# Eight transposes change places with the next two score matmuls in an attention kernel

## The chip, the cores and the metric

The kernel runs on all 8 cores of one Trainium2 chip. Each core runs the same program on its own data, and there is no exchange between cores. The metric is the device time of the slowest core, in microseconds (us). Before the change it is 3066.5 us, the median of 3 runs (3065.61 to 3288.79).

## The reference

```python
# x: (4, 4096, 2048) f32, viewed by attention as 4 sequences of 4096 tokens, 16 heads of 128
xq, xk, xv = (x @ wq.T), (x @ wk.T), (x @ wv.T)            # per head: 128 columns
scores = einsum('bqhd,bkhd->bhqk', xq, xk)                 # no scaling
probs  = softmax(scores, axis=-1)
x = layernorm(x + einsum('bhqk,bkhd->bqhd', probs, xv) @ wo.T)
# then a routed low-rank layer: 8 experts of rank 64, the best one per token
h = einsum('nd,erd->ner', x, A); y = einsum('ner,eor->neo', h, B) / 64
x = layernorm(x + y[best expert] * its softmax weight)
```

A core holds 2048 query tokens of one sequence and all 4096 keys of it.

## The kernel before, in words

A core goes through 16 heads, one pass each. Its attention work is cut into 1024 **turns**, 64 to a head: turn s of a head takes one block of 128 queries against 1024 of the 4096 keys, so four turns make a block of 128 queries (a row R) and 16 turns make a group G of 512 queries. Each turn runs through these steps, on different engines and in different turns of the program:

1. TensorE, `scores(s)`: two matmuls of 128x512 into one half of `psS` (line 336). It waits for the exponent of turn s-2 (line 334), which frees that half.
2. VectorE, `maximum(s)`: the row maximum of the 1024 scores (line 620).
3. ScalarE, `exponent(s)`: exp with that maximum, into the buffer of probabilities (line 509). After the fourth turn of a row, `factors` (line 516) on ScalarE and `gains` (lines 631 to 637) on VectorE work out the four scales that join the four maxima.
4. VectorE, `rescale`: multiplies each chunk of probabilities by its scale (line 644), two chunks in a turn.
5. TensorE, `turned(i)`: eight 128x128 transposes turn chunk i into `psQ` (line 350). `psQ` is a single buffer, so it waits until chunk i-1 has been copied out (lines 345 to 348).
6. `place(i)`: copies `psQ` to SBUF. VectorE does it for every fourth chunk (line 651, i a multiple of 4), ScalarE for the other three (line 500). On either engine it stands ahead of the maximum or the exponent of turn i+11.
7. TensorE, `values(G, ...)`: 32 matmuls of a group with the turned probabilities (line 363), two or three in a turn. They run 27 turns behind the scores, and one turn in 16 (turn 11 of each 16) has none.

Between the steps of attention TensorE works out the keys, queries and values of the next head: `project` (line 324) has 320 matmuls of 128x512 and 8 jobs of four transposes in a head (line 319), spread over its 64 turns, so 5 matmuls in a turn and 6 in every eighth. The results lie in the two halves of `psP`, and ScalarE copies them out in the turn after the one in which a job ends, behind `place` and ahead of `exponent` (lines 488 to 493). A job waits until the half it writes has been copied out (line 316).

The order of each engine's instructions is the order in which the Python code writes them. There is no scheduler. The order on TensorE in a turn is the loop of lines 390 to 401. The last head's pass, turns 960 to 1023, has no next head to project (but for one job of transposes), so a turn there holds two score matmuls, two matmuls of `values` and eight transposes. From turn 1013 on the output projection (`out_project`, line 381) fills the turns with six matmuls each, and after the last score the turns go on for 27 more without scores.

GpSimd issues the loads of activations and weights, each behind a semaphore that the projections raise, and SyncE the stores.

Of the kernel before, what the change touches and what calls it, by code (L numbers as in the profile page):

```python
# [26 lines left out]
def build_nc():  # L27
# [99 lines left out]
    NSTEP = 64 * H  # L127
    NRB = 16 * H
    NG = 4 * H
    TLAG = 10  # L130
# [33 lines left out]
    def turn_units(s):  # L164
        hp = s // 64 + 1
        n = len(units[hp])
        if hp == H:
            return units[hp] if s % 64 == 6 else []
        return [units[hp][u] for u in range(n) if u * 64 // n == s % 64]
# [32 lines left out]
    def evac_count(i):  # L202
        return (3 * (i // 4) + i % 4, i // 4 + 1)
# [4 lines left out]
    with nc.Block() as block:  # L208
# [89 lines left out]
        def _(eng):  # L298
            def project(p, k):
                kind, hp, t = jobs[p]  # L300
                bank = psP[:, bank_of[p] * 512:(bank_of[p] + 1) * 512]
                if k == 0:
                    if p == 0:
                        eng.wait_ge(sW0, 16)
                    if p == 1:
                        eng.wait_ge(sW[0], 16)
                    if hp >= 1 and (kind, t) == ("K", 0):
                        eng.wait_ge(sW[hp % 2], 16 * (hp // 2 + 1))
                    if kind == "K":
                        eng.wait_ge(sX[t % 2], x_count(hp, t))  # L310
                    if kind == "T":
                        if p == job_no[("T", 0, 0)]:
                            eng.wait_ge(sLd, 16)
                        eng.wait_ge(sPE, job_no[("V", hp, t)] + 1)
                    if prev_user[p] >= 0:
                        eng.wait_ge(sPE, prev_user[p] + 1)
                if kind == "T":
                    for j in range(4):
                        mm = eng.transpose(bank.bitcast(BF16)[:, j * 128:(j + 1) * 128],  # L319
                                           VT[t % 2][:, j * 128:(j + 1) * 128], identb[:, :])  # L320
                    mm.then_inc(sPJ, 1)
                    return
                m = "KQV".index(kind)
                mm = eng.matmul(bank, WB[hp % 2][:, m * 2048 + k * 128:m * 2048 + (k + 1) * 128],  # L324
                                XB[t % 2][:, k * 512:(k + 1) * 512], start=(k == 0), stop=(k == 15))
                if k == 15:
                    mm.then_inc(sPJ, 1)

            def scores(s):
                h, r, c = s // 64, (s % 64) // 4, s % 4  # L330
                if s % 64 == 0:
                    eng.wait_ge(sPE, job_no[("K", h, 7)] + 1)
                if s >= 2:
                    eng.wait_ge(sE, s - 1)
                for j in range(2):
                    mm = eng.matmul(psS[:, (s % 2) * 1024 + j * 512:(s % 2) * 1024 + (j + 1) * 512],  # L336
                                    QB[h % 2][:, r * 128:(r + 1) * 128],
                                    KB[h % 2][:, c * 1024 + j * 512:c * 1024 + (j + 1) * 512],
                                    start=True, stop=True)
                mm.then_inc(sS, 1)  # L340

            def turned(i):
                R, c = i // 4, i % 4
                eng.wait_ge(sRS, i + 1)
                if i >= 1:
                    acts, dves = evac_count(i - 1)
                    eng.wait_ge(sTA, acts)
                    eng.wait_ge(sTD, dves)
                for w in range(8):
                    mm = eng.transpose(psQ[:, w * 128:(w + 1) * 128],  # L350
                                       PB[R % 4][:, c * 1024 + w * 128:c * 1024 + (w + 1) * 128], identb[:, :])
                mm.then_inc(sTP, 1)

            def values(G, first, last):
                if first == 0:
                    eng.wait_ge(sTA, 12 * (G + 1))
                    eng.wait_ge(sTD, 4 * (G + 1))
                    if G % 4 == 0:
                        eng.wait_ge(sPE, job_no[("T", G // 4, 7)] + 1)
                    if G >= 1:  # L360
                        eng.wait_ge(sO, G)
                for kt in range(first, last):
                    mm = eng.matmul(psO[:, :],  # L363
                                    VB[(G // 4) % 2][:, kt * 128:(kt + 1) * 128],
                                    PT[G % 2][:, kt * 512:(kt + 1) * 512],
                                    start=(kt == 0), stop=(kt == 31))
                if last == 32:
                    mm.then_inc(sAV, 1)

            def out_project(n, dc):  # L370
                i, g = n // 4, n % 4
                if dc == 0:
                    if n == 0:
                        eng.wait_ge(sPE, len(jobs))
                    if i == 0:
                        eng.wait_ge(sWO[g], 16)
                    if n % 16 == 0:
                        eng.wait_ge(sAO[i // 4], 16)
                    if n > 1:
                        eng.wait_ge(sR1, n - 1)  # L380
                mm = eng.matmul(psD[:, (n % 2) * 512:(n % 2 + 1) * 512],  # L381
                                AO[i // 4][:, dc * 512 + (i % 4) * 128:dc * 512 + (i % 4 + 1) * 128],
                                WO[:, g * 8192 + dc * 512:g * 8192 + (dc + 1) * 512],
                                start=(dc == 0), stop=(dc == 15))
                if dc == 15:
                    mm.then_inc(sOP, 1)
# [3 lines left out]
            for s in range(NSTEP + VLAG):  # L390
                if s < NSTEP:
                    scores(s)
                    for p, k in turn_units(s):
                        project(p, k)
                for q in range(ORATE * (s - OFIRST), min(ORATE * (s - OFIRST + 1), 16 * NIN)) if s >= OFIRST else ():
                    out_project(q // 16, q % 16)
                u = s - VLAG
                if u >= 0 and AV_FIRST[u % 16] < AV_FIRST[u % 16 + 1]:
                    values(u // 16, AV_FIRST[u % 16], AV_FIRST[u % 16 + 1])
                if 0 <= s - TLAG < NSTEP:  # L400
                    turned(s - TLAG)

            eng.wait_ge(sE, NSTEP)

# [434 lines left out]
```

## Time and profile before

| | before |
|---|---|
| time of the profiled execution | 3065.71 us |
| its span (slowest core) | 3064.2 us |
| spans of the 8 cores | 3051.4 to 3064.2 us |
| PE (matmul) busy | 2867.6 us, 94% |
| DVE busy | 2194.0 us, 72% |
| ACT busy | 2104.7 us, 69% |
| mean granted TensorE clock, this core | 0.987 |
| chain that ended last | PE 83%, DMA 5%, DVE 5%, issue 4%, ACT 3% |

The page gives the busy share of each engine also in 40 slices of the span. This is TensorE's row and the clock's. A digit is a tenth, and 9 is 90% or more:

```profile
PE   5589999999999999999999999999999996899996
PEclk9899999999999999999999999999999999999997
```

The first three slices are the first head's projections and the start of attention. Slices 4 to 33 are the passes of heads with a projection beside them. The slice with a 6 is the last pass, and what follows is the output projection and the expert layer.

In the rows below, a row of the timeline has its start in us, its duration in us, the engine, the line of the kernel, the operation with what it writes and reads, and how many instructions were merged. In brackets stands how long the engine was idle ahead of it and what ended the wait. PE is TensorE's matmuls, PEld its loads of weights, DVE VectorE, ACT ScalarE.

### The profile page before, as it was taken

To read this page: it belongs to the slowest core of one execution; us is meant where nothing else is said; L and a number is where in the kernel's file an instruction comes from. 1 tells how busy PE (TensorE), PEld (TensorE's weight loads), DVE (VectorE), ACT (ScalarE), POOL (GpSimd) and SP (SyncE) were. 2 spreads that over 40 slices of the span, in tenths; PEclk is the share of its full clock that TensorE was granted. 3 is DMA by queue.
4 is the path that set the end of the run, shared out by engine and by line. 5 is a ranking of instruction groups with operands and counts; after the bars stand their busy time and mean duration, and the time that the engine had idled before them with its cause. 6 is when DMAs were issued, how large, how long until landed. Compare 5 with 4: busy or idle time off the path is not lost.

```text
span 3064.2 us, 61154 instructions; the slowest of 8 cores (3051.4 to 3064.2 us)
## 1 busy us (share of the span) xinstructions
PE 2867.6 (94%) x19650; PEld 1549.4 (51%) x20032; DVE 2194.0 (72%) x4160; ACT 2104.7 (69%) x3858; POOL 91.7 (3%) x172
## 2 busy tenths in 40 slices
PE   5589999999999999999999999999999996899996
PEld 2245555555555555555555555555555553444442
DVE  0077878777878777877787877887787788725554
ACT  1167777777777777777777777777777777636665
POOL 0000000000000000000000000000000000000000
PEclk9899999999999999999999999999999999999997
DMA  9966665666657565656575747475746447172221
GB/s 142 153 125 114 125 123 113 123 121 118 132 114 135 111 129 107 132 109 133 114 135 107 143 94 147 96 142 101 138 98 131 87 87 128 39 169 70 76 70 69
DMA packets 44559, 352.15 MB, mean 115 GB/s; under 512 B 4448, under 2 KB 20832, under 8 KB 23008
## 3 DMA queue, kind: packets, MB, share of 16 engines
q0 software_dynamic: 24192, 314.62, 55.0%
q1 hardware_dynamic: 20064, 33.60, 3.1%
q8 instruction: 177, 2.90, 0.4%
q14 instruction: 126, 1.03, 0.1%
HBM read 637.64 MB, written 25.17 MB: 216 GB/s over the span
## 4 chain that ended last, share of the span: by engine, by line
PE 83%; DMA 5%; DVE 5%; issue 4%; ACT 3%; another core or an unknown queue 1%; DVEq 0%; ACTq 0%; POOL 0%; POOLq 0%
PE psP L324 31%; PE psQ L350 14%; PE psO L363 13%; PE psS L336 12%; PE psD L381 7%; DMA big<-xch 4%; DVE negm L620 3%; PE psE L454 2%; PE psH L440 2%; PE psP L319 1%; DMA big<-wh 1%; ACT big L509 1%; ACT big L500 1%; DVE big L644 1%
## 5 line engine op out<-in xcount | busy, mean ns | idle before, releaser
L620 DVE TENSOR_REDUCE negm<-psS 128x1 f32<-128x1024 f32 x1024 | 1251.2, 1222 | 513.4 <-PE psS L336 367.0
L324 PE MATMUL psP<-big 128*128 128x512 bf16 x5109 | 1287.0, 382 | 74.8 <-DMA big<-xch 71.7
L509 ACT ACTIVATE big<-psS,negm 128x1024 bf16<-128x1024 f32 x768 | 856.4, 1115 | 477.1 <-DVE negm L620 475.9
L324 PEld LDWEIGHTS psP<-big 128*128 128x128 bf16 x5120 | 500.0, 98 | 674.7 <-issue 97.9
L363 PE MATMUL psO<-big 128*128 128x512 bf16 x2042 | 598.0, 379 | 0.4
L336 PE MATMUL psS<-big 128*128 128x512 bf16 x1725 | 540.4, 380 | 16.9 <-ACT big L509 0.6
L350 PEld LDWEIGHTS psQ<-identb,big 128*128 128x128 bf16 x6144 | 396.4, 98 | 254.2 <-issue 113.0
L350 PE MATMUL psQ<-identb,big 128*128 128x128 bf16 x6144 | 468.4, 219 | 43.5 <-ACT big L500 35.4
L500 ACT COPY big<-psQ 128x512 f32<-128x512 f32 x768 | 442.5, 576 | 13.0 <-PE psQ L350 12.9
L509 ACT ACTIVATE pb<-psS,negm 128x1024 bf16<-128x1024 f32 x256 | 285.1, 1114 | 183.3 <-DVE negm L620 182.9
L644 DVE TENSOR_SCALAR big<-big,gch 128x1024 bf16<-128x1024 bf16 x768 | 335.3, 478 | 0.0
L363 PEld LDWEIGHTS psO<-big 128*128 128x128 bf16 x2048 | 198.0, 98 | 228.2 <-issue 2.9
L381 PE MATMUL psD<-big 128*128 128x512 bf16 x998 | 230.1, 379 | 1.4
L651 DVE COPY big<-psQ 128x512 f32<-128x512 f32 x256 | 176.9, 691 | 31.8 <-PE psQ L350 26.9
L350 PEld LDWEIGHTS psQ<-identb,pb 128*128 128x128 bf16 x2048 | 134.6, 98 | 74.4 <-issue 18.2
L350 PE MATMUL psQ<-identb,pb 128*128 128x128 bf16 x2048 | 156.1, 219 | 10.6 <-ACT big L500 9.7
L493 ACT CAST big<-psP 128x512 bf16<-128x512 f32 x192 | 112.6, 586 | 75.2 <-PE psP L324 75.2
L336 PEld LDWEIGHTS psS<-big 128*128 128x128 bf16 x2048 | 157.7, 98 | 4.8 <-issue 4.0
L381 PEld LDWEIGHTS psD<-big 128*128 128x128 bf16 x1024 | 98.9, 98 | 113.7
L509 ACT ACTIVATION_READ_ACCUMULATOR big<-psS,negm 128x1 f32 x768 | 149.6, 195 | 0.0
L229 POOL DMA_DIRECT2D big<-xch x120 | 66.0, 550 | 2292.7 <-PE psP L324 2246.2
L644 DVE TENSOR_SCALAR pb<-pb,gch 128x1024 bf16<-128x1024 bf16 x256 | 111.7, 479 | 0.0
(80 smaller groups left out, 1303.9 us busy)
## 6 DMA issues: line engine op xcount, KB each, us to landing
big<-xch POOLq DMA_DIRECT2D x128, 2048.0 KB, 13.6
big<-wh POOLq DMA_DIRECT2D x15, 1536.0 KB, 23.7
adram<-ost SPq DMA_DIRECT2D x64, 128.0 KB, 5.7
big<-woch POOLq DMA_DIRECT2D x4, 2048.0 KB, 39.8
big<-adram SPq DMA_DIRECT2D x4, 2048.0 KB, 13.0
y<-big SPq DMA_DIRECT2D x8, 1024.0 KB, 4.3
y<-pb SPq DMA_DIRECT2D x8, 1024.0 KB, 4.3
big<-xres POOLq DMA_DIRECT2D x13, 512.0 KB, 7.5
```

What stands on the lines that cost most here:

```text
L229: eng.dma_start(XB[t % 2][:, :], xch.ap()[t, :, :]).then_inc(sX[t % 2], 16)
L324: mm = eng.matmul(bank, WB[hp % 2][:, m * 2048 + k * 128:m * 2048 + (k + 1) * 128], XB[t % 2][:, k * 512:(k + 1) * 512], start=(k == 0), s ...
L336: mm = eng.matmul(psS[:, (s % 2) * 1024 + j * 512:(s % 2) * 1024 + (j + 1) * 512], QB[h % 2][:, r * 128:(r + 1) * 128], KB[h % 2][:, c * 1 ...
L350: mm = eng.transpose(psQ[:, w * 128:(w + 1) * 128], PB[R % 4][:, c * 1024 + w * 128:c * 1024 + (w + 1) * 128], identb[:, :])
L363: mm = eng.matmul(psO[:, :], VB[(G // 4) % 2][:, kt * 128:(kt + 1) * 128], PT[G % 2][:, kt * 512:(kt + 1) * 512], start=(kt == 0), stop=(k ...
L381: mm = eng.matmul(psD[:, (n % 2) * 512:(n % 2 + 1) * 512], AO[i // 4][:, dc * 512 + (i % 4) * 128:dc * 512 + (i % 4 + 1) * 128], WO[:, g * ...
L493: eng.copy(dst[:, t * 512:(t + 1) * 512], bank).then_inc(sPE, 1)
L500: eng.copy(PT[G % 2].bitcast(F32).rearrange("p (k q) -> p k q", k=32)[:, 8 * c:8 * c + 8, j * 64:(j + 1) * 64], psQ[:, :].bitcast(F32).rea ...
L509: eng.activation(PB[R % 4][:, c * 1024:(c + 1) * 1024], psS[:, (s % 2) * 1024:(s % 2 + 1) * 1024], AF.Exp, bias=negm[:, b + c:b + c + 1], ...
L620: eng.reduce_max(negm[:, b + c:b + c + 1], psS[:, (s % 2) * 1024:(s % 2 + 1) * 1024], axis=AX.X, negate=True).then_inc(sM, 1)
L644: eng.tensor_scalar(p, p, gch[:, b + c:b + c + 1], TINY, ALU.mult, ALU.max).then_inc(sRS, 1)
L651: eng.tensor_copy(PT[G % 2].bitcast(F32).rearrange("p (k q) -> p k q", k=32)[:, 8 * c:8 * c + 8, j * 64:(j + 1) * 64], psQ[:, :].bitcast(F ...
```

## The change

In turn s TensorE used to do the scores of turn s, the projection, the output projection, `values`, and at the end the transposes of chunk s-10. Now it does the scores of turn s, then the transposes of chunk s-11, and then the rest. So chunk i is turned behind the scores of turn i+11 and no longer ahead of them. Nothing else is different: `TLAG`, from which the other engines take their order, has its old value.

```diff
             for s in range(NSTEP + VLAG):
                 if s < NSTEP:
                     scores(s)
+                if 0 <= s - 1 - TLAG < NSTEP:
+                    turned(s - 1 - TLAG)
+                if s < NSTEP:
                     for p, k in turn_units(s):
                         project(p, k)
...
                 u = s - VLAG
                 if u >= 0 and AV_FIRST[u % 16] < AV_FIRST[u % 16 + 1]:
                     values(u // 16, AV_FIRST[u % 16], AV_FIRST[u % 16 + 1])
-                if 0 <= s - TLAG < NSTEP:
-                    turned(s - TLAG)
```

TensorE, in the body, at a turn 10 of 16 (`psQ` rows are the transposes of a chunk, `psS` scores, `psP` the projection, `psO` `values`). Before:

```order
L363 MATMUL psO<-big 128x512 x2
L350 MATMUL psQ<-identb,pb 128x128 x8
L336 MATMUL psS<-big 128x512 x2
L324 MATMUL psP<-big 128x512 x4
L319 MATMUL psP<-identb,big 128x128 x4
L363 MATMUL psO<-big 128x512 x2
```

With the change:

```order
L363 MATMUL psO<-big 128x512 x2
L336 MATMUL psS<-big 128x512 x2
L350 MATMUL psQ<-identb,pb 128x128 x8
L324 MATMUL psP<-big 128x512 x4
L319 MATMUL psP<-identb,big 128x128 x4
L363 MATMUL psO<-big 128x512 x2
```

The eight transposes and the two score matmuls have changed places. The projection's own four transposes (L319) now have eight transposes more between the turn's scores and themselves.

TensorE, in the last pass, beginning with the last job of the projection. Before:

```order
L336 MATMUL psS<-big 128x512 x2
L319 MATMUL psP<-identb,big 128x128 x4
L363 MATMUL psO<-big 128x512 x2
L350 MATMUL psQ<-identb,pb 128x128 x8
L336 MATMUL psS<-big 128x512 x2
L363 MATMUL psO<-big 128x512 x2
```

With the change:

```order
L336 MATMUL psS<-big 128x512 x2
L350 MATMUL psQ<-identb,big 128x128 x8
L319 MATMUL psP<-identb,big 128x128 x4
L363 MATMUL psO<-big 128x512 x2
L336 MATMUL psS<-big 128x512 x2
L350 MATMUL psQ<-identb,pb 128x128 x8
L363 MATMUL psO<-big 128x512 x2
```

A turn's scores no longer stand behind a turning and its wait. They stand directly behind `values`. The orders of VectorE, ScalarE, GpSimd and SyncE are what they were.

## Rows read from the trace of the kernel before

**Rows 1.** Busy time by stretch: PE, PEld, DVE, ACT, POOL; clock, DMA share, GB/s

```profile
500.00:1000.00 500.00, 491.25 (x3481) 271.98 (x3546) 398.32 (x711) 371.83 (x709) 15.39 (x28) 1.00 0.62 119
2560.00:2580.00 20.00, 13.28 (x99) 7.03 (x102) 16.30 (x31) 14.33 (x30) 0.00 (x0) 0.91 1.02 186
```

**Rows 2.** Waits between 2490 and 2640 us: us in total, times, longest

```profile
PE psQ L350 <- ACT big L500: 38.8, 29, 1.9
```

**Rows 3.** Timeline of one period of the last pass

```profile
2556.38 0.61 PE L350 MATMUL psQ<-identb,big 128*128 128x128 bf16 x8 [1.33 <-ACT big L500]
...
2557.16 0.69 DVE L651 COPY big<-psQ 128x512 f32<-128x512 f32 x1
...
2557.77 1.21 DVE L620 TENSOR_REDUCE negm<-psS 128x1 f32<-128x1024 f32 x1
...
2559.08 1.11 ACT L509 ACTIVATE big<-psS,negm 128x1024 bf16<-128x1024 f32 x1 [1.50 <-DVE negm L620]
...
2560.18 0.28 ACT L516 ACTIVATE fch<-negm,negM 128x4 f32<-128x4 f32 x1
2560.37 0.57 ACT L500 COPY big<-psQ 128x512 f32<-128x512 f32 x1
...
2561.19 0.61 PE L350 MATMUL psQ<-identb,big 128*128 128x128 bf16 x8 [1.72 <-ACT big L500]
2561.45 0.23 DVE L637 TENSOR_SCALAR gch<-fch,den 128x4 f32<-128x4 f32 x1
...
2561.64 0.59 PE L336 MATMUL psS<-big 128*128 128x512 bf16 x2
...
2562.34 1.22 DVE L620 TENSOR_REDUCE negm<-psS 128x1 f32<-128x1024 f32 x1 [0.67 <-PE psS L336]
...
2563.66 1.11 ACT L509 ACTIVATE big<-psS,negm 128x1024 bf16<-128x1024 f32 x1 [1.12 <-DVE negm L620]
...
2564.76 0.57 ACT L500 COPY big<-psQ 128x512 f32<-128x512 f32 x1
...
2565.59 0.61 PE L350 MATMUL psQ<-identb,pb 128*128 128x128 bf16 x8 [1.33 <-ACT big L500]
```

**Rows 4.** Timeline, the same transposes in the last pass's first and last period

```profile
2510.16 0.61 PE L350 MATMUL psQ<-identb,big 128*128 128x128 bf16 x8
...
2630.14 0.61 PE L350 MATMUL psQ<-identb,big 128*128 128x128 bf16 x8 [1.33 <-ACT big L500]
```

**Rows 5.** Timeline of a score pair that waited for the exponent two turns back

```profile
161.69 1.11 ACT L509 ACTIVATE big<-psS,negm 128x1024 bf16<-128x1024 f32 x1 [1.45 <-DVE negm L620]
...
163.04 0.59 PE L336 MATMUL psS<-big 128*128 128x512 bf16 x2 [0.18 <-ACT big L509]
```

**Rows 6.** Timeline, one of the first turnings, where no `values` run yet

```profile
195.27 0.61 PE L350 MATMUL psQ<-identb,big 128*128 128x128 bf16 x8 [0.42 <-ACT big L500]
```

**Rows 7.** Timeline of a turn 7 in the body

```profile
1544.86 0.59 PE L336 MATMUL psS<-big 128*128 128x512 bf16 x2
...
1545.29 1.03 PE L324 MATMUL psP<-big 128*128 128x512 bf16 x4
...
1545.60 0.57 ACT L493 CAST big<-psP 128x512 bf16<-128x512 f32 x1
...
1546.32 0.38 PE L319 MATMUL psP<-identb,big 128*128 128x128 bf16 x4
```

**Rows 8.** Timeline of turns 10 to 12 of 16 in the body

```profile
1315.87 1.03 PE L324 MATMUL psP<-big 128*128 128x512 bf16 x4
...
1316.17 0.57 ACT L500 COPY big<-psQ 128x512 f32<-128x512 f32 x1
...
1317.38 0.38 PE L319 MATMUL psP<-identb,big 128*128 128x128 bf16 x4 [0.48 <-ACT big L493]
...
1318.03 0.61 PE L350 MATMUL psQ<-identb,big 128*128 128x128 bf16 x8
...
1322.85 0.61 PE L350 MATMUL psQ<-identb,big 128*128 128x128 bf16 x8
```

## The prediction

> **What bounds the kernel now.** I first read the busy time by stretch. In the body, the stretches in which a projection runs beside attention, TensorE is busy for 491 of 500 us at a granted clock of 1.00 [rows 1]. An order of the same instructions can win there only what lies in waits. In the last pass it is busy for 13 of 20 us, and VectorE for 16.3 [rows 1]. So no engine is full there, and a chain of waits sets the pace. The list of waits says which: TensorE waits 38.8 us for ScalarE's copy of `psQ` ahead of a turning [rows 2]. Then I followed the timeline through one period of the last pass, four turns [rows 3]. The reader should see two legs.
>
> Leg A starts at the turning of chunk i, whose copy VectorE makes (2556.38). The copy starts 0.78 us later, the maximum queued behind it 0.61, its exponent 1.31, the factors 1.10, ScalarE's copy of chunk i+1 0.19, and the turning of i+2 another 0.82 after that: 4.81 us. Leg B goes from that turning (2561.19) through the scores behind it (0.45), their maximum (0.70), exponent (1.32) and the next copy (1.10) to the turning of i+4 (0.83): 4.40 us. Together they are 9.21 us, the whole period. From 2510.16 to 2630.14 us there are 13 of them [rows 4]: 13 x 9.21 is 119.7, and the rows are 120.0 apart.
>
> **The change part by part.** Nothing is added or removed. Eight transposes, 0.45 us from the start of a turning to the scores behind it [rows 3], change places with two score matmuls, 0.43 us from their start to the projection's [rows 7]. TensorE's own work is the same, and this part costs 0. On GpSimd and SyncE nothing moves. Their loads wait for ends of projection jobs, and those stand behind the same instructions as before. The orders of ScalarE and VectorE stay too.
>
> *Last pass.* Leg A begins and ends with a turning and has no score matmul that waits on a turning in between, so it stays at 4.81. Leg B loses its first step: the scores now run ahead of the turning of i+2, as soon as their buffer is free. A waiting score pair starts 1.35 us after the exponent two turns back [rows 5]. That is 2559.08 + 1.35 = 2560.43, before the turning at 2561.19. Next in line for the maximum is VectorE's own queue: its small operations end with `gch` at 2561.45 + 0.23 = 2561.68 [rows 3]. So the maximum starts 0.50 us after the turning instead of 1.15, and leg B is 0.50 + 1.32 + 1.10 + 0.83 = 3.75 us. Two checks on what is late next. The scores ahead of the turning of i+4 wait for the exponent at 1.82: 1.82 + 1.35 + 0.43 = 3.60, under 3.75. VectorE is ready for the copy of i+4 at about 4.5 (two maxima and four rescales behind 0.50, my estimate from their 1.14 and 0.8 us spacings), and the turning asks for it at 3.75 + 0.78 = 4.53. It just fits. The period becomes 8.56, **0.65 us less, 13 times: 8.5 us.** Ends: 0 if VectorE or another wait fills the gap, and 13 x 0.67 = 8.7 if its whole wait goes [rows 3].
>
> *First turnings.* From turn 11 to turn 27 no `values` run yet, and TensorE waits as in the last pass, 0.42 us at the end of leg B [rows 6]. The projection is there, so leg B is now bound by TensorE: two turns of (0.43 + 0.45 + 5 x 0.216) are 3.92 us, over 3.75. Four periods and a bit win nearly the whole 0.42: **1.6 us**, between 0 and 1.8.
>
> *Body, turn 7.* Twice in a head the projection's transposes stand fifth in a turn and wait for a copy of `psP` from the turn before. They could start at 1545.29 + 4 x 0.216 = 1546.15 and start at 1546.32: 0.17 us lost [rows 7]. ScalarE makes no copy of `psQ` in such a turn, so the copy of `psP` stays where it is, 0.74 after the scores' start, and frees the transposes at 1.46. With eight transposes ahead of it the job is reached at 0.43 + 0.45 + 0.86 = 1.74. The wait is gone: 0.17 x 2 x 15 heads, **5.1 us**. Ends: 0 and 5.1.
>
> *Body, turn 10.* The same job in turn 10 has ScalarE's copy of `psQ` ahead of that of `psP`. It starts at 1316.73 at best and did at 1317.38: 0.65 lost [rows 8]. The copy started at 1316.17, 0.73 after the scores' start at 1315.44 (1315.87 - 0.43), and the job 1.21 after it. Now the copy waits for a turning behind the scores: 0.43 + 0.78 = 1.21, so the job starts at 2.42 and could at 1.74, a loss of 0.68. That is 0.03 x 2 x 15, **0.9 us more**, between -19 (the wait goes) and +5.
>
> *Body, leg A.* Turn 11 has no `values`, so two turns are shorter than leg A and the turning at 1322.85 comes 4.82 us after that at 1318.03 [rows 8]. The turning, its copy, the maximum behind it and all that follows move together, by 0.88 us against the scores. So leg A costs what it did, and I take 0. What covers that later maximum: the scores two turns on can start at 0.43 + 0.78 + 0.61 + 1.31 + 1.35 = 4.48 us, and two turns of five projection matmuls and two of `values` take 2 x (0.43 + 0.45 + 1.08 + 0.43) = 4.78. **0.30 us of cover** is left of 1.18. These two turns also exceed leg A by nothing (4.78 against 4.81).
>
> *Drain.* After the last scores the orders are identical: 0.
>
> Sum: 8.5 + 1.6 + 5.1 - 0.9 = 14.3 us. From the profiled execution's 3065.7, which is 0.8 under the median of 3066.5, that gives **3051 us**.
>
> **A rule against it.** In the last pass TensorE waits 1.33 and 1.72 us in each period [rows 3], and the clock was 0.91 in one stretch of it against 1.00 in the body [rows 1]. The Trainium skill, TensorE: Matmul & The Clock Gate, section "A second HAM failure mode: psum-queue depth-cycling", says that short idles between groups of matmuls can make the clock fall back again and again. By that rule the last pass would gain nothing and could lose. It is the fourth rival below.
>
> **The rivals.**
>
> 1. *The last pass does not give its 8.5 us.* VectorE's readiness for the copy of i+4 was within 0.03 us of the turning's. If its stream is 0.4 us longer, half the gain goes, if 0.65, all of it. For: VectorE is busy 16.3 of 20 us [rows 1]. Against: every step above is a start to start read from rows. Time: 3065.7 - 5.8 = 3060, or 3056 with half.
> 2. *Nothing that can be seen.* The waits in the body move by 0.17 us and could reappear at the next job. Time 3066.
> 3. *Slower: scores behind a late exponent in the body.* The maximum behind VectorE's copy now starts 0.88 us later after its scores, and the score pair two turns on waits for that exponent. Beyond the 0.30 us of cover each further 0.1 us costs 0.1 x 240 groups of four turns = 24 us, and TensorE is full there, so nothing hides it. It takes 0.30 us more than I read to lose at all, and 0.55 to be 2% slower. For: cover falls from 1.18. Against: where two turns are shortest, at turn 11, leg A makes the turning wait anyway. At 0.4 us more the kernel takes 3051 + 24 = 3075.
> 4. *Slower: the clock falls in the last pass.* If it ran at 1.2 GHz instead of 2.4, a period's TensorE work of 4 x (0.43 + 0.43 + 0.45) = 5.24 us doubles to 10.48, above 8.56: 1.92 x 13 = 25 us, 3076. Against: the waits get shorter, and the body's clock was 1.00.
> 5. *More than forecast.* The other waits of the projection's jobs go as well, up to 19 us: 3032 to 3045.
>
> **How the numbers follow.** Forecast 0.66 (3046 to 3055), rival 1 0.14 (3055 to 3062), rival 2 0.07, rival 3 0.05, rival 4 0.02, rival 5 0.06. A range from 3043 to 3063 holds the forecast and rival 1, 0.80. A difference of 2% is 61 us, about what a measurement of this kernel can tell from no change. All waits of TensorE in the body are below that (9 us in 500 [rows 1], some 40 in all), so a gain of 2% is next to impossible: 0.01. Slower by 2% needs rival 3 in full: 0.02. Within 2%: 0.97.
>
> **What the changed profile would show.** Last pass: VectorE's maximum behind `gch` without its wait of 0.67, turnings of VectorE's chunks 8.5 to 8.6 us apart, and leg A still 4.8. Turn 7: the projection's transposes 1.74 us after the scores with no wait. Turn 10: 2.4 us after the scores. Body: the turning after a turn 12's scores still 4.8 us behind that of turn 11. The prediction is wrong if leg A changes, if a score pair in the body waits for an exponent, or if VectorE's copy in the last pass starts later than 0.8 us after its turning.

## The result, and the profile after

The changed kernel takes 3052.39 us, the median of 7 runs (3048.47 to 3561.88). The kernel before took 3065.64 us in the same comparison (7 runs, 3063.49 to 3410.44). The ratio is 0.9952, with a 95% interval from 0.9938 to 0.9966: 14.7 us less, and between 10 and 19. The forecast was 3051, 14.3 us less. (The highest times, here and below, are runs in which the cores of a die had a lower clock; every ratio leaves them out.)

The two executions that were profiled show different cores, core 1 after and core 6 before. The page after begins:

```profile
span 3049.4 us, 61536 instructions; the slowest of 8 cores (3034.5 to 3049.4 us)
...
PE 2891.4 (95%) x20032; PEld 1547.7 (51%) x20032; DVE 2186.0 (72%) x4160; ACT 2107.5 (69%) x3858; POOL 91.9 (3%) x172
```

The spans of the eight cores went from 3051.4–3064.2 to 3034.5–3049.4. The busy time of PE is no gauge here, since the trace of core 6 before has 19650 matmuls and this one all 20032. Core 3 has all of them in both executions, and there TensorE is busy for 494.84 of the 500 us from 500 on before and for 494.85 after. The busy time by stretch, which answers to [rows 1], has the columns PE, PEld, DVE, ACT, POOL, clock, DMA share and GB/s:

```profile
500.00:1000.00 500.00, 495.12 (x3556) 272.84 (x3554) 398.60 (x713) 373.64 (x711) 15.28 (x28) 1.00 0.62 119
...
2545.00:2565.00 20.00, 15.30 (x119) 7.09 (x120) 17.98 (x36) 15.44 (x32) 0.00 (x0) 1.00 1.00 165
```

In the last pass VectorE is now busy for 18.0 of 20 us, where it was 16.3. TensorE still idles for a quarter of the time. The list of waits from 2475 to 2625 us (total, times, longest) says for what:

```profile
PE psS L336 <- ACT big L510: 19.7, 30, 1.2
PE psS L336 <- ACT pb L510: 6.5, 10, 1.2
...
DVE negm L621 <- PE psS L336: 2.0, 5, 0.5
```

The 38.8 us of [rows 2], waits of a turning for ScalarE's copy, have become 26.2 us of waits of a score pair for an exponent. The order on TensorE decides whose name the wait has. What shortened the period is that the wait of VectorE's maximum for scores is all but gone: 2.0 us, where the window of [rows 2] has 12.6.

One period of the last pass, to be laid beside [rows 3]. A row has its start, duration, engine, line and operation:

```profile
2541.22 0.61 PE L350 MATMUL psQ<-identb,big 128*128 128x128 bf16 x8
...
2543.92 1.11 ACT L510 ACTIVATE pb<-psS,negm 128x1024 bf16<-128x1024 f32 x1 [1.50 <-DVE negm L621]
...
2545.21 0.57 ACT L501 COPY big<-psQ 128x512 f32<-128x512 f32 x1
2545.27 0.59 PE L336 MATMUL psS<-big 128*128 128x512 bf16 x2 [1.24 <-ACT pb L510]
...
2546.03 0.61 PE L350 MATMUL psQ<-identb,big 128*128 128x128 bf16 x8 [0.17 <-issue]
2546.28 0.23 DVE L638 TENSOR_SCALAR gch<-fch,den 128x4 f32<-128x4 f32 x1
...
2546.42 1.22 DVE L621 TENSOR_REDUCE negm<-psS 128x1 f32<-128x1024 f32 x1
...
2547.73 1.11 ACT L510 ACTIVATE big<-psS,negm 128x1024 bf16<-128x1024 f32 x1 [0.36 <-DVE negm L621]
...
2548.83 0.58 ACT L501 COPY big<-psQ 128x512 f32<-128x512 f32 x1
2549.08 0.59 PE L336 MATMUL psS<-big 128*128 128x512 bf16 x2 [0.42 <-ACT big L510]
...
2549.66 0.61 PE L350 MATMUL psQ<-identb,big 128*128 128x128 bf16 x8
...
2550.44 0.69 DVE L652 COPY big<-psQ 128x512 f32<-128x512 f32 x1
```

Leg A, from 2541.22 to 2546.03, is 4.81 us, as it was. Leg B, from there to 2549.66, is 3.63 us where it was 4.40. Its maximum (2546.42) stands directly behind `gch`, 0.39 us after the turning, and waits for nothing. The period is 8.44 us. It was 9.21. Thirteen periods, from the transposes of chunk 948 to those of chunk 1000, take 109.8 us on every core, where they took 119.9 to 120.2. Core 1 before had a granted clock of 1.00 throughout them and took 119.9, so the clock of 0.91 on core 6 in [rows 1] is not what set the period.

In the body, these rows of turn 7 answer to [rows 7]. The projection's transposes come 1.74 us after the scores and wait for nothing:

```profile
1543.71 0.59 PE L336 MATMUL psS<-big 128*128 128x512 bf16 x2
...
1545.45 0.39 PE L319 MATMUL psP<-identb,big 128*128 128x128 bf16 x4
```

And these of turns 10 to 12 answer to [rows 8]. First the scores of turn 10 and the projection's transposes, then the turnings of turns 11 and 13:

```profile
1313.02 0.59 PE L336 MATMUL psS<-big 128*128 128x512 bf16 x2
...
1315.43 0.38 PE L319 MATMUL psP<-identb,big 128*128 128x128 bf16 x4 [0.50 <-ACT big L494]
...
1316.51 0.61 PE L350 MATMUL psQ<-identb,big 128*128 128x128 bf16 x8
...
1321.33 0.61 PE L350 MATMUL psQ<-identb,big 128*128 128x128 bf16 x8
```

One kind of wait is missing from the prediction's sum. It is the projection's for a load of activations (`DMA big<-xch`). From 200 to 2500 us it comes to 9.0 us over the eight cores before and 6.6 us after, but its share changes from core to core: 4.6 us on core 2 before and none after, 1.4 us on core 1 before and 3.7 after. To see the change without these waits, take cores that have none. On core 3 this is the stretch from the projection's transposes ahead of the scores of turn 8 to the first matmuls of the output projection in turn 1013. It has the same instructions in both orders. Before, then after:

```profile
165.31 0.38 PE L319 MATMUL psP<-identb,big 128*128 128x128 bf16 x4 [0.94 <-ACT big L493]
...
2629.08 1.46 PE L381 MATMUL psD<-big 128*128 128x512 bf16 x6
```

```profile
159.68 0.38 PE L319 MATMUL psP<-identb,big 128*128 128x128 bf16 x4 [0.94 <-ACT big L494]
...
2606.86 1.46 PE L381 MATMUL psD<-big 128*128 128x512 bf16 x6
```

That is 2463.8 us before and 2447.2 after, 16.6 less. Cores 4 and 5 agree (16.8 and 16.5; core 5 waits 0.2 us for a load in either). On core 1, the slowest after, it is 14.6 less, with 2.3 us more of waits for loads. I call this time the **attention stretch** below, and give it for cores without a wait for a load and with a mean granted clock of 0.987 or more. Ahead of it the cores differ by more than the change is worth: it begins between 158.7 and 172.2 us, and the slowest cores are among those that begin late.

### The profile page after: what moved, and what is told of

The parts are those of the page before. It is cut to its first block, busy times and chain, and to the rows that moved or that the text cites. A ratio compares the mean times of both kernels' runs of the same rounds, so it can differ in the third digit from the quotient of the medians.

```text
span 3049.4 us, 61536 instructions; the slowest of 8 cores (3034.5 to 3049.4 us)
## 1 busy us (share of the span) xinstructions
PE 2891.4 (95%) x20032; PEld 1547.7 (51%) x20032; DVE 2186.0 (72%) x4160; ACT 2107.5 (69%) x3858; POOL 91.9 (3%) x172
## 4 chain that ended last, share of the span: by engine, by line
PE 87%; DMA 5%; issue 3%; DVE 3%; ACT 2%; DVEq 0%; ACTq 0%; POOL 0%; POOLq 0%
PE psP L324 33%; PE psQ L350 14%; PE psO L363 13%; PE psS L336 13%; PE psD L381 7%; DMA big<-xch 5%; PE psE L455 2%; PE psH L441 2%; DVE negm L621 2%; PE psP L319 1%; ACT big L494 1%; DVE big L645 0%; PE psT L414 0%; ACT big L537 0%; ACT big L539 0%
## 5 line engine op out<-in xcount | busy, mean ns | idle before, releaser
L324 PEld LDWEIGHTS psP<-big 128*128 128x128 bf16 x5120 | 463.1, 99 | 457.8 <-issue 102.5
L336 PE MATMUL psS<-big 128*128 128x512 bf16 x2048 | 609.6, 379 | 28.4 <-ACT big L510 21.4
L336 PEld LDWEIGHTS psS<-big 128*128 128x128 bf16 x2048 | 196.1, 98 | 283.1 <-issue 68.8
```

## The experiments

In the edits below `ahead(s)` says whether a turn has the new order. It stands in the loop of TensorE like this, and `ahead(s) = True` is the changed kernel, `False` the one before:

```diff
                 if s < NSTEP:
                     scores(s)
+                if ahead(s) and 0 <= s - 1 - TLAG < NSTEP:
+                    turned(s - 1 - TLAG)
...
+                if not ahead(s + 1) and 0 <= s - TLAG < NSTEP:
+                    turned(s - TLAG)
```

### The last pass alone, and all but the last pass

```diff
+            def ahead(s): return s >= NSTEP - 64      # last_only
+            def ahead(s): return s < NSTEP - 64       # body_only
```

> Only the turns of the last pass (960 on) have the new order; turns before it are as in the kernel before. My theory (the gain is in two legs of waits, and the last pass holds most of it): the period of four turns in the last pass falls from 9.21 us to the changed kernel's 8.44, 13 times, so 10 us less than before, 3055 to 3056 us. Rival (the gain is spread over the body, where TensorE is full): 3063 us or more.

> The new order in all turns but those of the last pass. My theory: the last pass keeps its period of 9.21 us; the first turnings give about 2 us, the two turns 7 of a head 0.17 us each (5 us in 15 heads), two turns 10 of a head cost 0.03 us each, and waits for loads of activations take some of it back: 4 to 6 us less than before, 3060 to 3062 us. Rival (the gain is in the body): 3053 us. Rival (the body loses because scores wait for exponents): above 3066 us.

The last pass alone took 3056.73 us, ratio 0.9971 (0.9959 to 0.9983), which is 9 us less than the 3066.36 of the kernel before. All but the last pass took 3062.26, ratio 0.9982 (0.9970 to 0.9993), 5.5 us less. The two parts add up to the whole, 14.4 of 14.7. The attention stretch says the same with less spread: 2453.3 us (2452.9 to 2453.5) with the last pass alone, 10.5 less than before, and 2457.8 (2457.7 to 2457.9) with the rest alone, 6.0 less, 16.5 of 16.6 together. Two turnings a period apart, first of the last pass alone, then of all but the last pass:

```profile
2545.59 0.61 PE L350 MATMUL psQ<-identb,big 128*128 128x128 bf16 x8
...
2554.04 0.61 PE L350 MATMUL psQ<-identb,big 128*128 128x128 bf16 x8
```

```profile
2542.65 0.61 PE L350 MATMUL psQ<-identb,big 128*128 128x128 bf16 x8 [1.33 <-ACT big L506]
...
2551.86 0.61 PE L350 MATMUL psQ<-identb,big 128*128 128x128 bf16 x8 [1.34 <-ACT big L506]
```

The first are 8.45 us apart, the second 9.21 with the old waits. So the period depends on the order of that pass and on nothing that came before it.

### Leg A made longer on purpose

Leg A is not changed by the new order, and the body has turns that it bounds. To test that, VectorE got a needless reduction of 256 columns ahead of its copy of `psQ`, once in four turns. Its result is used by nothing.

```diff
                 def place(i):
+                    eng.reduce_max(extra[:, i // 4 % 64:i // 4 % 64 + 1], psQ[:, 0:256], axis=AX.X)
                     ...
```

> The kernel before, with a needless maximum over 256 turned values ahead of each copy that VectorE makes of the transposes: leg A grows by it in each group of four turns (I estimate 0.3 us). My theory: two turns give leg A 4.78 us (4.99 with a turn of six projection matmuls, 4.57 at turn 11) and it needs 4.81 + 0.3, so 0.8 us more is lost in 16 turns, 50 us in the body, 4 in the last pass: about 3120 us. Rival (VectorE's idle time covers it): 3066 us.

> The changed kernel with the same needless maximum. My theory: leg A has the same length and the same room in both orders, so this costs the same as in the kernel before, about 55 us, and the two kernels stay 13 us apart: about 3107 us. Rival (the copy now stands 0.88 us later against the scores and only 0.30 us covers the scores two turns on): it costs clearly more than in the order before, so this kernel comes out level with the other or slower.

The old order with it took 3126.26, ratio 1.0192 (1.0175 to 1.0209), 59 us more. The new order with it took 3116.72, ratio 1.0158 (1.0141 to 1.0174) to the kernel before and so 63 us over the changed one, where 55 were expected. First turns 11 to 13 of the old order, with the reduction that stands in front of the copy, then those of the new:

```profile
1305.21 0.61 PE L351 MATMUL psQ<-identb,big 128*128 128x128 bf16 x8
...
1306.01 0.42 DVE L652 TENSOR_REDUCE extra<-psQ 128x1 f32<-128x256 bf16 x1
...
1310.37 0.61 PE L351 MATMUL psQ<-identb,big 128*128 128x128 bf16 x8 [0.43 <-ACT big L501]
```

```profile
1306.34 0.61 PE L351 MATMUL psQ<-identb,big 128*128 128x128 bf16 x8
...
1309.38 1.12 ACT L511 ACTIVATE big<-psS,negm 128x1024 bf16<-128x1024 f32 x1 [2.01 <-DVE negm L622]
...
1310.73 0.59 PE L337 MATMUL psS<-big 128*128 128x512 bf16 x2
...
1311.50 0.61 PE L351 MATMUL psQ<-identb,big 128*128 128x128 bf16 x8 [0.17 <-issue]
```

Leg A is 5.16 us, 0.34 more, in either order. The price is not the same, though. The attention stretch is 2523.8 us in the old order (core 2), 60.0 more, and 2513.8 to 2514.5 in the new, 66.6 to 67.3 more. Most of the difference is turn 7. The 0.17 us that the projection's transposes wait there lie between the two turnings of a leg A, which are 5.16 us apart before and 5.00 after on core 3. With the reduction they are 5.15 us apart in both orders at the job in turn 55 of 64, and at the one in turn 7 of 64 mostly 5.15 in the old order and 5.2 to 5.3 in the new. So what the new order wins at these turns is gone.

The rival of this run, which is rival 3 of the prediction, is half seen. In the rows of the new order the scores of turn 13 start 1.35 us behind the exponent of turn 11 (1309.38 to 1310.73), the distance of [rows 5]. They stand 4.82 us behind the scores of turn 11, where the changed kernel has 4.56. So the pair does wait for the exponent, by 0.26 us, though its row names no wait. It costs nothing by itself, since the same exponent holds back the turning behind the pair for longer: 2.12 us from the exponent to the turning (1309.38 to 1311.50), and only 1.35 + 0.43 = 1.78 through the pair.

### One order for one turn in four

If leg A is a bound in the body, a turning that ends it should stand as late in the turns as it can, and one that begins it as early. Leg A begins at the turning of a chunk i that is a multiple of 4, in turn i + 11, and ends at that of i + 2.

```diff
+            def ahead(s): return s % 4 == 1      # turn_one_of_four
+            def ahead(s): return s % 4 == 3      # turn_three_of_four
```

> Only in turns with s mod 4 = 1 do the scores stand ahead of the transposes; in the other three they stand behind them as before. My theory: leg A (VectorE's copy to the turning two chunks later) gets 0.88 us more room in the body, so the 0.24 us lost at each turn 12 and 0.04 at each second turn 4 go (17 us), but the two turnings of a turn with s mod 4 = 1 are only 1.51 us apart and need 1.57, 0.05 us lost about 180 times (9 us). In the last pass the scores of turn 4k+6 stand behind the second of them, which puts the period at about 8.8 us, 0.4 less than before (5 us). First turnings 1 us. In all 13 to 16 us less than before: about 3050 us. Turns 7 and 10 of 16 lose what they lost before. Rival (each turn gives a fourth of the gain): 3062 us.

> Only in turns with s mod 4 = 3, those with VectorE's copy, do the scores stand ahead of the transposes. My theory: leg A now begins 0.88 us later in TensorE's order and ends where it did, so two turns give it 3.9 us where it needs 4.81: 0.9 us lost in most groups of four turns, 0.7 where a turn has six projection matmuls and 1.1 at turn 11, 3.4 us in 16 turns, about 200 us in the body, and nothing won in the last pass (period 9.21): about 3260 us. Rival (each turn gives a fourth of the gain): 3062 us.

The first took 3029.89 us, ratio 0.9888 (0.9870 to 0.9905): 34 us less than before where 16 were expected. The second took 3140.92 us at best, ratio 1.0245 (1.0223 to 1.0267): 75 us more where about 195 were. The signs are right and both sizes are wrong. The cause is one slip of mine, which the rows show. In the first:

```profile
1339.63 0.59 PE L336 MATMUL psS<-big 128*128 128x512 bf16 x2
...
1341.16 0.38 PE L319 MATMUL psP<-identb,big 128*128 128x128 bf16 x4
...
1341.81 0.61 PE L350 MATMUL psQ<-identb,big 128*128 128x128 bf16 x8
...
1346.81 0.61 PE L350 MATMUL psQ<-identb,big 128*128 128x128 bf16 x8
```

In the second:

```profile
1312.87 0.61 PE L350 MATMUL psQ<-identb,big 128*128 128x128 bf16 x8
...
1317.68 0.61 PE L350 MATMUL psQ<-identb,big 128*128 128x128 bf16 x8 [0.43 <-ACT big L506]
```

I had moved a turning by 0.88 us, its own length and that of the scores. But a turning that goes from ahead of a score pair to behind it passes the score pair alone, 0.43 us. So leg A gets 0.43 us of room in the first, and the turning at 1346.81 waits for nothing, 5.00 us behind its start. In the second it loses 0.43, the turning waits 0.43 us, and leg A stands at 4.81. Counted again with 0.43, the losses in 16 turns of the second are 0.46 + 0.25 + 0.68 + 0.25, less the 0.28 that the kernel before loses already: 1.36, times 60 groups of 16 turns, 82 us, less the 5 of turn 7, which has the new order here. That gives 77, and 75 were measured (76 in the attention stretch).

The first wins more than the room for leg A, which I had not counted at all. In turn 10 the projection's transposes stand only 1.53 us behind the scores (1339.63 to 1341.16), 0.23 us later than four matmuls behind scores allow, where they lost 0.65 before and 0.68 in the changed kernel. The scores of turn 9 stand 0.43 earlier against turn 10 when the turning is behind them, and ScalarE's queue with them. The 34 us are then about 13 of turn 10 (0.43 x 30), 14.4 of turn 12, 2.4 of turn 4, and 6.9 of the last pass, which has this order in one turn in four. That is 36.7. The attention stretch, 2426.0 to 2427.0 us, is 37 to 38 less than before. Hardly any load is late here: 1.1 us of such waits on all eight cores together.

In its last pass the same turnings are 8.68 us apart, and those waits of a turning for ScalarE are back at 0.57, where the changed kernel has none:

```profile
2531.93 0.61 PE L350 MATMUL psQ<-identb,pb 128*128 128x128 bf16 x8 [0.57 <-ACT big L506]
...
2540.61 0.61 PE L350 MATMUL psQ<-identb,big 128*128 128x128 bf16 x8 [0.57 <-ACT big L506]
```

### Two ways to give leg A its room in turn 12 alone

In the kernel before and in the changed one alike, the turnings of turn 11 and turn 13 are 4.82 us apart, and TensorE has to wait there because turn 11 has no `values`. Either turn 11 gets some, or the turning of turn 11 alone goes back to where it was.

```diff
-    AV_FIRST = [0, 0, 3] + [6 + 2 * i for i in range(14)]
+    AV_FIRST = [2 * i for i in range(17)]       # even_values
```

```diff
+            def ahead(s): return s % 16 != 11     # turn_eleven_back
```

> The changed kernel with two matmuls of the second attention product in every turn, turn 11 of 16 too, and not none there and three in each of the next two turns. My theory: two turns around turn 11 then last 4.78 us and not 4.57, so the turning of turn 13 loses 0.03 us and not 0.24, 60 times: 12 to 13 us less, about 3040 us. Rival (the matmuls in turn 11 wait for the copy of the group before, since its buffer is single): nothing won, or slower.

> The changed kernel, with turn 11 of each 16 put back to the order before: its transposes stand at the end of turn 10, ahead of its scores. My theory: leg A around turn 11 then has one pair of score matmuls (0.43 us) more between its two turnings, 5.00 us for 4.81, so the 0.24 us lost at turn 12 go, 60 times: 14 us less than the changed kernel, 3038 us. Rival (the loss at turn 12 comes from the missing matmuls and stays): 3052 us.

They took 3040.56 us, ratio 0.9913 (0.9893 to 0.9932), and 3036.8, ratio 0.9911 (0.9893 to 0.9928), both as expected, 25 to 27 us less than before. With `values` in turn 11 the work between fills leg A to the last 0.04 us; with the turning put back there are 4.99 us and no wait:

```profile
1312.68 0.61 PE L350 MATMUL psQ<-identb,big 128*128 128x128 bf16 x8
...
1317.50 0.61 PE L350 MATMUL psQ<-identb,big 128*128 128x128 bf16 x8
```

```profile
1308.08 0.61 PE L350 MATMUL psQ<-identb,big 128*128 128x128 bf16 x8
...
1313.07 0.61 PE L350 MATMUL psQ<-identb,big 128*128 128x128 bf16 x8
```

The attention stretch is 2435.5 us (core 4 alone, since the others had a clock of 0.983 or less or waited for loads) and 2432.5 to 2432.8, so 11.7 and some 14.6 less than in the changed kernel. So leg A in the body cost the kernel before and the changed one alike 12 us or a little more, and both edits get them.

### ScalarE copies the projection first

The other loss that stays is turn 10's: ScalarE copies `psQ` ahead of `psP`. Here it takes them the other way round, in the two turns of a head in which that job waits, 26 and 42 of 64, each the turn 10 of its 16.

```diff
+                early = s < NSTEP - 64 and s % 64 in (26, 42)
+                if early:
+                    for p in turn_jobs(s - 1):
+                        evacuate(p)
                 if 0 <= i < NSTEP and i % 4 != 0:
                     place(i)
...
-                if 1 <= s <= NSTEP:
+                if 1 <= s <= NSTEP and not early:
```

> The changed kernel, with ScalarE copying the projection's result ahead of the transposes at the two turns 10 of a head in which the projection's own transposes wait for it (turns 26 and 42 of 64). My theory: those transposes start when TensorE reaches them, 1.74 us after the scores and not 2.41, 0.67 x 30 = 20 us less than the changed kernel: 3032 us, less if loads of activations become late. Rival (the copy of the transposes, 0.46 us later, delays the next turning instead): 3052 us.

It took 3034.15, ratio 0.9893 (0.9878 to 0.9908), 18 us less than the changed kernel. The attention stretch is 2426.9 to 2427.2 us, 20.2 less, which is the 20 expected; late loads took the rest from the slowest core, which waited 8.3 us for them. The wait of 0.50 us is gone from turn 10:

```profile
1305.01 1.03 PE L324 MATMUL psP<-big 128*128 128x512 bf16 x4
...
1305.87 0.39 PE L319 MATMUL psP<-identb,big 128*128 128x128 bf16 x4
```

### The combinations

The first is the changed kernel with `copy_first` and `even_values` together. The second places each turn's order by what the runs had shown: the new one in the last pass, in turns 1 of 4 and in turns 7 of 16, with `copy_first`.

```diff
+            def ahead(s): return s >= NSTEP - 64 or s % 4 == 1 or s % 16 == 7
```

> The changed kernel with both cures: the projection's result copied first at turns 10, and two matmuls of the second attention product in every turn. My theory: the two losses are separate and add, 18 + 12 us less than the changed kernel: 3022 us, a few more if loads of activations become late as TensorE's waits go. Rival (one hides behind the other): 3034 us.

> The version that the readings point to: scores ahead of the transposes in the whole last pass, and before it only in turns with s mod 4 = 1 and in turn 7 of 16; and the projection's result copied first at turns 10. Against the kernel with turns s mod 4 = 1 alone (3030 us) my theory gives: last pass at a period of 8.44 and not 8.68, 3 us; turn 7's wait of 0.17, 5 us; what is left of turn 10's wait, 0.2 x 30, 6 us: 3016 us. With TensorE's waits gone, the loads of activations bound the body, and some of it may come back as waits for them: up to 3022 us. Rival (the loads already bound it): 3030 us.

The first took 3029.99 us as a median, from 3014.03 to 3083.59, ratio 0.9877 (0.9834 to 0.9921). That interval holds the 3022 that were expected and also no gain over either half. The trace tells more. On cores 4, 5 and 6 the attention stretch is 2414.6 to 2415.2 us, some 32 less than in the changed kernel, and the two halves gave 20.2 and 11.7. So the two losses are separate and add, and rival "one hides behind the other" fell.

The second took 3026.29, ratio 0.9887 (0.9870 to 0.9905), where 3016 to 3022 were expected. That is a miss: by ratio it is no better than the one turn in four alone (0.9888). Two things show in the trace. Turn 7 did not give its 5 us. On core 6, in turn 55 of a head:

```profile
1515.35 0.59 PE L336 MATMUL psS<-big 128*128 128x512 bf16 x2
...
1516.22 1.03 PE L324 MATMUL psP<-big 128*128 128x512 bf16 x4
...
1516.53 0.58 ACT L499 CAST big<-psP 128x512 bf16<-128x512 f32 x1
...
1517.25 0.38 PE L319 MATMUL psP<-identb,big 128*128 128x128 bf16 x4
```

The transposes could start at 1516.22 + 0.86 = 1517.08 and lose 0.17 us, as in [rows 7]. The scores of turn 7 moved forward past the turning and ScalarE did not: its copy of `psP` now stands 1.18 us behind them and not 0.74.

The other thing is loads. Every core waits for them, between 0.8 us (cores 1 and 2) and 7.8 (core 7, the slowest), 26.0 on the eight cores together. Why they come late in this kernel is not shown. It is not the pace of the body alone: the first combination has the shorter attention stretch and 7.1 us of such waits on its eight cores, and five of them have none, while `copy_first`, which is slower, has 17.0. Nor are they all that sets core 7 apart: the spans of cores 1 and 2 are 17 and 19 us shorter, but 9 and 11 of that lie ahead of the attention stretch.

## Why the prediction was right, step by step, and where it was not

- **The last pass.** The mechanism was right, leg B alone gets shorter and leg A is 4.81 us. The term was mis-sized: the prediction took 0.65 us off a period, 8.5 us in 13, and it was 0.77, 10.0 us in 13. The step was "its small operations end with `gch` at ... 0.23". I had the maximum start at `gch`'s recorded end. After, `gch` starts at 2546.28 and the maximum at 2546.42, 0.14 us later. So it stands 0.39 us behind the turning and not 0.50, and leg B is 3.63 and not 3.75. The end of the range that I gave for this term, 8.7, was too low for the same reason. The trace before has such a start already: the small maximum at 2559.10 lasts 0.16 us, and the next one starts at 2559.20. The run with the last pass alone won 9 us, with an interval that can't tell 8.5 from 10; its attention stretch is 10.5 us shorter.
- **VectorE in time for the copy.** It started 0.78 us after its turning (2549.66 to 2550.44), as in [rows 3]. Rival 1 fell, though this was the closest step. It was less close than the prediction says. Its own terms put VectorE ready at 0.50 + 2 x 1.14 + 2 x 0.8 = 4.4 us behind the turning and not 4.5. After the change its last `rescale` ends at 4.32, and the copy starts at 4.41.
- **The first turnings.** 1.6 forecast. On core 1 the time from the projection's transposes ahead of turn 8 to those of turn 26 was 43.17 us before (170.04 to 213.21), and the same instructions take 40.96 us now (172.16 to 213.12). (It begins 2.1 us later in this execution, ahead of any turning, so that the change has no part in that.) That is 2.2, with one turn 7 in it (0.17), so about 2.0, a little above my end of 1.8.
- **Turn 7.** 1.74 us after the scores and no wait, as written.
- **Turn 10.** 2.41 us after the scores (1313.02 to 1315.43) where 2.42 stood, and the loss stays. `copy_first` shows that it was there to be had: 18 us.
- **Leg A in the body.** 4.82 us (1316.51 to 1321.33), as before, at no cost. The cover was misread: 0.30 us is right where two turns last 4.78, but turns 11 and 12 last 4.56 together, and there the scores of turn 13 start 1.43 us behind the exponent of turn 11, so 0.08 us are left. No pair is listed as waiting for an exponent. With leg A 0.34 us longer such pairs do wait, inside leg A and so at no price of their own. By the same rows, rival 3's price of 24 us for each 0.1 us beyond the cover is the price of a longer leg A, in either order. Its 0.55 us "to be 2% slower" is also short by its own terms: with the 14.3 us won first, it takes 0.30 + 0.1 x (61 + 14.3) / 24 = 0.61.
- **The loads, a term put at nothing.** "On GpSimd and SyncE nothing moves" is right for the order of their instructions, and the sum has no term for waits for loads. There are such waits in both executions, and they grew on core 1, the slowest after. On that core 13 heads took 2049.14 us before and 2047.07 after, 2.1 us less, where the terms of turns 7 and 10 give 0.28 a head, 3.6 in all. Its waits for loads went from 1.4 us to 3.7. On core 3, which waits for none, the 13 heads took 2048.62 and 2045.10 us, 3.5 less. So the terms hold, and the loads took some 2 us back on that core. That the change itself made loads late is not shown, as the waits of all eight cores together fell, from 9.0 to 6.6 us.

Where no load is late, the attention stretch is 16.6 us shorter: about 10 in the last pass, 2 in the first turnings and 4 in turns 7 and 10. The forecast was 14.3. The slowest cores of the two profiled executions are 14.8 us apart: core 1 after begins its attention stretch 1.3 us later than core 6 before, and waits 1.9 us longer for loads. So the mechanisms are shown, and that 14.3 and 14.7 agree so closely is in part luck.

**The clock.** From 2475 to 2625 us the granted clock is 1.00, that is 2.4 GHz, while TensorE waits up to 1.24 us in each period. The rule of the Trainium skill (TensorE: Matmul & The Clock Gate, "A second HAM failure mode: psum-queue depth-cycling") on short idles between groups of matmuls did not take hold there, and rival 4 fell. Before, the clock between 2560 and 2580 us is 0.91 on cores 0 and 6 and 1.00 on the other six, and the 13 periods of cores 0 and 6 took 120.0 us against core 1's 119.9. Rival 2 fell by the interval, which ends 10 us under no change. Rival 5 was not this change's, but `turn_one_of_four` and `copy_first` show that its 20 to 35 us were in the kernel, at places that the change doesn't reach.

## What to carry to other kernels

Where no engine is full, follow the chain leg by leg through one period, ask of each leg whether the moved instruction lies in it or at both its ends, and expect the gain only from the legs in which it lies. When an instruction changes places with a neighbour, it moves by the neighbour's length alone; count again for each turn, because the same move that gives room at one place (turn 1 of 4) takes it at another (turn 3 of 4), and one rule for all turns is seldom the best. The time of the slowest core mixes the change with a late start and with late loads. So read a change of half a percent also from the same stretch of instructions on cores that wait for no load: here that gave 16.6 us where the times gave 14.7 within 10 to 19, and showed that two cures add where the times could not.

## What the runs showed of the hardware

VectorE started a maximum 0.14 us after the start of `gch`, the operation of 4 columns ahead of it, whose recorded duration is 0.23 us (2546.28, 2546.42). Its duration is not what the next one in the queue has to wait, and a start-to-start distance is the better term.

The word after an arrow is not always what an engine waited for. The turning at 2546.03 has "[0.17 <-issue]" and the one at 2549.66 has nothing, as if both waited for no one. From the start of ScalarE's copy of `psQ` to the turning there are 0.82 us (2545.21 to 2546.03) and 0.83 (2548.83 to 2549.66), the same steps as in [rows 3], where the wait had ScalarE's name. So the copy still ends both legs; the score pair ahead of the turning, which waited for its exponent (2543.92 to 2545.27 is 1.35, 2547.73 to 2549.08 too, as in [rows 5]), only fills most of the idle time.
